# An earlier second-batch norm for a routed feed-forward stage, with GpSimd's bias addition behind the scaling and the transposes at other chunks

## The diff under test

Steps 0 to 3 of the second batch's norm move in front of `d_sum` of chunk 0, directly behind the last attention sums, and step 4 moves from behind the sum of chunk 3 to behind that of chunk 1. The transposes move from chunks 5 and 6 to chunks 3 and 4, and the input layer of batch 1 from behind chunk 6 to behind chunk 5. GpSimd's bias addition waits, in both batches, for the scaling of the rows (`d_xn`) and no longer for the centring (`norm_xc`).

```diff
-        D_NORM = ((0, 1), (2, 3), (), (4,))
-        D_TR_AT, D_IN_AT = {5: (3, 4), 6: (5,)}, 6
+        D_NORM = ((), (4,))
+        D_TR_AT, D_IN_AT = {3: (3, 4), 4: (5,)}, 5
...
             def d_bias_out(b):
                 t = slice(b * J, (b + 1) * J)
-                pool.wait_ge(s("norm_xc"), nth("d", b))
+                pool.wait_ge(s("d_xn"), b + 1)
                 pool.tensor_tensor(h[:, t, :], h[:, t, :], plain[:, K_BOD:K_BOD + D].unsqueeze(1).broadcast_to([P, J, D]),
                                    ALU.add).then_inc(s("d_hb"), 1)
...
             c_scale_v(NCS - 1)
             c_add(1)
+            dve.wait_ge(s("h2"), 2)
+            for i in range(4):
+                norm_step(dve, "d", 1, i)
...
             for n in range(NDS):
                 d_sum(n)
-                if n == 0:
-                    dve.wait_ge(s("h2"), 2)
                 for i in D_NORM[n] if n < len(D_NORM) else ():
                     norm_step(dve, "d", 1, i)
```

## The program it belongs to

```python
def _layernorm(x, axis=-1, eps=1e-05):
    m = jnp.mean(x, axis=axis, keepdims=True)
    v = jnp.var(x, axis=axis, keepdims=True)
    return (x - m) / jnp.sqrt(v + eps)

def _L0_ffn_ref(x, route_id, Wi, bi, Wr, br, Ws, bs, Wo, bo):
    h = relu(flat @ Wi.T + bi)                       # 64 -> 128
    for l in range(2):
        shared = (einsum('nd,shd->snh', h, Ws[l]) + bs[l]).mean(axis=0)
        routed = h @ Wr[l, e].T + br[l, e]           # e: the expert of the token's group, 64 groups of 36 tokens
        h = relu(shared + routed + h)
    out = h @ Wo.T + bo                              # 128 -> 64

h = h + _L0_attn_ref(_layernorm(h), ...)             # stage c of the kernel
h = h + _L0_ffn_ref(_layernorm(h), ...)              # stage d
h = h + _L1_attn_ref(_layernorm(h), ...)             # stage e
```

## Where the time went without the edit

| | before |
|---|---|
| time, median of 3 runs | 495.22 us (493.04 to 499.99) |
| profiled execution: time, span | 493.71 us, 491.6 us |
| mean granted TensorE clock | 0.974 of full speed |
| busy: PE, DVE, ACT, POOL | 451.0, 201.2, 246.1, 49.6 us |
| stretch 98.70 to 106.20: span, PE busy, granted clock | 7.50 us, 5.10 us, 0.84 |
| stretch 106.20 to 114.90 | 8.70 us, 7.64 us, 0.94 |
| stretch 114.90 to 127.06 | 12.16 us, 9.06 us, 1.00 |
| stretch 127.06 to 145.50 | 18.44 us, 13.87 us, 0.98 |

### Its profile

One profiled execution on the slowest core, in us unless ns is written; L12 is line 12 of the kernel. 1 busy time (PEld: TensorE's weight loads), 2 busy tenths in 40 slices (PEclk: granted clock), 3 DMA queues, 4 the chain that ended last, 5 costly groups with the idle time before them and its releaser, 6 DMA issues.

```text
span 491.6 us, 16280 instructions
## 1 busy us (share of the span) xinstructions
PE 451.0 (92%) x7230; PEld 282.4 (57%) x7230; DVE 201.2 (41%) x415; ACT 246.1 (50%) x357; POOL 49.6 (10%) x49
## 2 busy tenths in 40 slices
PE   5999698878969999999999999999999999999971
PEld 2454575757754555656765576557664676567631
DVE  3657654946474321123061216122422324230546
ACT  2223443433316455565756575657565665556541
POOL 2001200112020000013000400013001300130010
PEclk9999997989988999999999999999999999999997
DMA  7933333300000000000000000000000000000000
GB/s 251 336 101 106 101 99 99 107 16 1 3 23 27 1 1 3 2 1 1 3 11 1 1 3 3 9 3 1 3 9 2 3 1 11 2 1 1 11 1 9
DMA packets 14726, 16.84 MB, mean 34 GB/s; under 512 B 4099, under 2 KB 12867, under 8 KB 14659
## 3 DMA queue, kind: packets, MB, share of 16 engines
q1 hardware_dynamic: 14594, 15.82, 10.6%
q0 software_dynamic: 64, 0.00, 0.0%
HBM read 15.22 MB, written 0.59 MB: 32 GB/s over the span
## 4 chain that ended last, share of the span: by engine, by line
PE 75%; issue 10%; DVE 9%; POOL 2%; ACT 2%; DMA 1%; ACTq 0%; SPq 0%; DVEq 0%; POOLq 0%
PE ps L860 26%; PE ps L879 25%; PE ps L535 3%; PE ps L519 2%; PE ps L718 2%; PE ps L832 2%; PE ps L434 2%; PE ps L823 2%; PE ps L671 2%; PE ps L786 1%; PE ps L929 1%; POOL stat L332 1%; PE ps L916 1%; DVE small L1181 1%; DVE xs L398 1%
## 5 line engine op out<-in xcount | busy, mean ns | idle before, releaser
L1530 ACT ACTIVATE big<-ps 128x768 f32<-128x768 f32 x216 | 175.0, 811 | 120.9 <-PE ps L860 119.6
L860 PE MATMUL ps<-big,x_t 64*64 64x384 f32 x1728 | 187.0, 485 | 0.3 <-DVE mid L1254 0.3
L879 PE MATMUL ps<-big,mid 64*64 64x384 f32 x1728 | 185.8, 482 | 0.0
L879 PEld LDWEIGHTS ps<-big,mid 64*64 64x64 f32 x1728 | 82.2, 133 | 57.1 <-issue 22.4
L860 PEld LDWEIGHTS ps<-big,x_t 64*64 64x64 f32 x1728 | 76.9, 133 | 41.9 <-issue 13.9
L332 POOL TENSOR_TENSOR stat<-stat 128x3 f32<-128x3 f32 (+2 forms) x13 | 16.3, 1256 | 388.7 <-DVE stat L391 388.7
L1248 DVE COPY big<-ps 128x384 f32<-128x384 f32 x24 | 13.4, 558 | 93.1 <-PE ps L823 93.1
L1489 ACT ACTIVATE mid<-ps,small 128x1152 f32<-128x1152 f32 (+7 forms) x18 | 16.0, 890 | 19.8 <-DVE small L1181 16.0
L718 PE MATMUL ps<-mid 64*64 64x64 f32 x816 | 19.0, 235 | 5.3 <-DVE mid L1162 3.6
L368 POOL TENSOR_TENSOR big<-small,big 128x24 f32<-128x24 f32 x5 | 20.8, 4164 | 28.4 <-DVE big L1307 28.4
L1077 DVE TENSOR_TENSOR front<-ps,mid 128x1024 f32<-128x1024 f32 x16 | 19.5, 1222 | 9.2 <-PE ps L519 9.2
(11 more groups left out here) (154 smaller groups left out, 418.4 us busy)
## 6 DMA issues: line engine op xcount, KB each, us to landing
big<-w_route SPq DMA_DIRECT2D x64, 128.0 KB, 2.1
mid<-gamma_t SPq DMA_DIRECT2D x8, 512.0 KB, 8.3
big<-w_factors SPq DMA_DIRECT2D x1, 576.0 KB, 11.2
out<-raw SPq DMA_DIRECT2D x6, 96.0 KB, 1.8
front<-x_stack SPq DMA_DIRECT2D x2, 256.0 KB, 4.6
big<-w_stack SPq DMA_DIRECT2D x1, 292.0 KB, 2.7
plain<-w_plain SPq DMA_DIRECT2D x1, 288.0 KB, 10.0
big<-w_late SPq DMA_DIRECT2D x1, 256.0 KB, 3.0
```

What stands on the lines that cost most here:

```text
L860: m = pe.matmul(ps[k * D:(k + 1) * D, o:o + CH], x, g_ring[u % GR][hd * D:(hd + 1) * D, :], start=True, stop=True)
L879: m = pe.matmul(ps[hd * D:(hd + 1) * D, o:o + CH], v, pe_ring[r * D:(r + 1) * D, n % RING, hd, :], start=first, stop=last, skip_group_chec ...
L1530: act.activation(pe_ring[:, n % RING, :, :], ps[:, o:o + 2 * BANK].rearrange("p (h t) -> p h t", h=2)[:, :, 0:CH], ACT.Tanh, scale=0.5 * f ...
```

## Measured

Change in run time: -0.58%.

The changed kernel takes 490.85 us (median of 20 runs, 488.97 to 492.78) and the kernel before, run beside it, 493.69 us (20 runs). The ratio is 0.9942, 95% interval 0.9928 to 0.9957: 2.84 us or 0.6% faster. Ratios leave out executions that took over 1.5% longer than the fastest of their kernel. The executions of both kernels differ in their mean granted clock.

A forecast was written before the change was run, and what follows sets the result against it. TensorE, waiting for the second batch's norm, was taken to set the pace. Waits removed 2.6 us plus bias addition 1.0 us make 3.6 us: 495.2 to 491.6 us, expected between 488.5 and 494.5.

The forecast's parts named there:

- The first two waits: TensorE between chunks 4 and 7: waits of 1.41 us for scaled rows and 0.93 us for the transposes' copy both go.
- The third wait: TensorE's 0.76 us wait for the relu that frees a bank, in the second batch's input layer: 0.5 us stays.
- The bias addition: GpSimd's addition beside the scaling: alone, batch 0's scaling takes 1.36 us, not 2.55; next reduction about 1.0 us earlier.
- way to the other side: GpSimd's addition slows VectorE on attention's last chain, 1.2 us; early norm stalls TensorE, clock drops: about 497 us; slower 0.02.
- The first sum: VectorE at chunk 0: the four early norm steps delay it at most 0.2 us, which four banks hide.

## Afterwards

### Why the prediction was right, and where its terms were off

**The main cause.** The kernel became 2.84 us faster (493.69 to 490.85 us) because TensorE no longer waits for the second batch's rows in the routed stage. In the trace before, it waited 1.41 us for the scaled rows, 0.93 us for the copy of the last transposed tile and 0.76 us for a relu that frees a PSUM bank; in the changed one only the last is left, at 0.79 us. The stretch from the first chunk to the first output fell from 19.22 to 16.90 us, by 2.32 us. Both halves of the change have a part in it. With the new schedule alone and the bias addition as before, the stretch fell by 1.41 us, and the wait for the rows was 0.85 us; the other 0.91 us comes from the addition out of the way of the second batch's scaling. That kernel took 491.01 us, ratio 0.9951 (0.9932 to 0.9970), which is most of the measured gain, but about 1 us of it goes with a higher granted clock in most of its executions (0.977, where most of the kernel before had 0.964 to 0.975).

**The first two waits: right.** The prediction had both vanish, and they did. They go for different reasons. With the norm early but the transposes at their old chunks, the 1.41 us was gone and the 0.93 us stayed (492.08 us): the first is the norm's, the second is won by the chunk of matmuls between the last transpose and the input layer. The prediction had the scaled rows ready near 114.4 us and chunk 3 ending at about 115; the trace has 114.74 and 115.05, so 0.3 us was to spare and not 0.6.

**The third wait: mis-sized.** The prediction left 0.5 us of it, for 2.6 us in all. It stayed whole, 0.79 us, since the third piece of the input layer still goes into the bank of the first, and ScalarE starts to empty that bank 0.96 us after the first piece starts (0.91 before). The term is 2.3 us.

**The bias addition: mechanism right, term mis-sized.** The prediction counted 1.0 us for the first batch's scaling out of the addition's way. The scaling did fall from 2.55 to 1.36 us, and the reduction behind it came 1.2 us earlier against the start of GpSimd's power. But the addition still has to run and now meets another VectorE instruction that it holds up, the scaling of the attention's values: 0.95 us instead of 0.25, ending 0.04 us behind the addition. Of 1.19 us, 0.70 came back, and the stretch from batch 0's power to chunk 0 shrank by 0.55 us. The prediction had named this contention as its way to the other side, with 1.2 us; it came at 0.70, and of the three instructions it listed only the value scaling was slowed, not the reduction or the reciprocal. With both additions moved behind the second batch's scaling, the value scaling took 0.25 us again and the kernel 488.91 us.

**The sum.** 2.3 + 0.55 = 2.9 us, where 3.6 us was forecast and 2.84 us was measured. The forecast time of 491.6 us lies only 0.75 us from the measured 490.85, and that is partly luck: it started from 495.22 us, the median of three runs, which is 1.53 us above the median of twenty (493.69), and the gain was counted 0.76 us too large, so that the two errors partly cancel. The first sum came 2.12 us behind the start of chunk 0 instead of 1.65, 0.47 us later and not 0.2; four banks hid it, as forecast. The early norm did not make TensorE stall.

**What the prediction left out of its sum: the granted clock.** It named a dropped clock only as a part of the way to the other side. The clock differs from one execution to the next and can move as much time as the small waits do. With only the bias addition's wait changed, the wait for the rows fell from 1.41 to 0.21 us, yet no gain was seen (ratio 1.0006, 0.9971 to 1.0040). In its trace TensorE was busy for 2.31 of the 4 us up to 122 us, the granted clock of the next 4 us was 0.57, and the stretch from the first chunk to the first output took 1.6 us more than its waits explain. In the kernel before, the same 4 us in front of chunk 7 had the same 2.31 us of work, and the clock stayed at 1.00: such waits can cost the clock, but do not always. With matmuls put into those waits the clock was 1.00 and the part behind them 1.57 us shorter. That this loss explains the missing gain is not shown. The traced execution, with the loss in it, was one of the faster ones (492.08 us, median 493.15), and three of the twelve, near 498.5 us at a mean clock of 0.954, have no trace.

The Trainium skill, page "TensorE: Matmul & The Clock Gate", section "What's actually happening", has two levels, 1.2 and 2.4 GHz, chosen by how busy TensorE has been lately. The traces agree on the levels: in slices of 1 us from 96 to 152 us the clock is 0.50 or 1.00, with values between only where it changes. On the choice, the pair of traces above shows that equal work in the 4 us before can be followed by either level.

**Left open.** The schedule alone gained about 1 us more in its median than its traced stretch explains (2.4 against 1.4 us), and at an equal granted clock of 0.977, which only two executions of the kernel before had, it gained 1.5 us. Fewer executions with a low clock would explain it; where in the kernel the others had it is not known, as each kernel has one trace.

### What to carry to other kernels

When a shared path makes one instruction slow, moving the other engine's work helps fully only if no instruction that it then meets is on the chain: here the first batch's addition paid 0.70 of 1.19 us back, and its result was not wanted until the first output, some 25 us later. Put a chunk of other matmuls between the step that makes a tile and the one that reads its copy: here that took away a wait of 0.93 us, for the change of a few chunk numbers. Read the granted clock behind each cluster of short waits, and sort the executions by their mean clock, before a difference of 1 or 2 us is put down to the waits: here a low clock behind such a cluster cost about 1.6 us in two traces and nothing in a third.

### What the runs showed of the hardware

- GpSimd's addition of 128x576 elements (1.40 us) held up two kinds of VectorE instructions until it ended, or nearly. A scaling with two SBUF inputs that started 0.07 us behind it took 2.55 us instead of 1.36 and ended 1.22 us behind the addition; a tensor-with-scalar multiplication of 64 elements per row took 0.95 us instead of 0.25, ending with the addition. A reduction from PSUM (0.55 us, as without the addition) and a reciprocal (0.15 us) beside it were not slowed.
- Not every GpSimd instruction does this. The same multiplication took 0.26 us beside GpSimd's power of 9 elements per row, which ran from 97.46 to 99.27 us in the changed kernel:

```profile
98.80 0.26 DVE L1162 TENSOR_SCALAR mid<-front,small 128x64 f32<-128x64 f32 x1
```

- The Trainium skill, page "SBUF — State Buffer", section "Who interferes with whom", has the rule: a VectorE instruction with two SBUF inputs contends with a GpSimd instruction that reads SBUF; one in a mode that uses both ports, which a tensor-with-scalar instruction can enter, contends with GpSimd too, and whichever came second waits for the other to end; a reduction never contends. The trace agrees on the first and the last (2.55 and 0.55 us), and the 0.95 us fits the second, though the trace does not name the mode.
- TensorE's granted clock went to 0.50 for over 3 us ahead of this stage's first chunk in seven of the eight traces (103 to 106 us in the changed kernel's); the one without it differs from the changed kernel by 0.70 us of earlier work on VectorE. The first batch's nine transposes took 2.27 us at the low clock and 1.42 us (1.09 + 0.33) at the full one.
- Behind two waits of 0.93 and 0.76 us in front of chunk 7 the clock went to 0.50 in two traces and stayed at 1.00 in a third, with TensorE busy for 2.31 of the 4 us before in each.
